# Attribute products of a gated message network: two half-height row groups with the bias added by VectorE, against full products with a row of ones

## The chip, the cores and the metric

The kernel runs on one core of one Trainium2 chip. The metric is the device time of one execution in microseconds (us), lower is better. TensorE is called PE here and its weight loads PEld; VectorE is DVE, ScalarE ACT, GpSimd POOL, SyncE SP.

## The reference, cut to what matters

Four graph layers run one after the other over 50,000 nodes of 256 values and 12,500 edges (src, dst, sorted by dst). The change lies in the third, whose per-edge part is this:

```python
ei = jnp.concatenate([x[src], edge_attr], axis=-1)        # 256 + 64 values
core = jnp.maximum(ei @ W1 + b1, 0.0) @ W2 + b2
gate = jax.nn.sigmoid(ei @ Wg + bg)
msg = gate * core
agg = jax.ops.segment_sum(msg, dst, num_segments=x.shape[0])
out = agg + x                                             # then layer norm, gamma, beta
```

The product of `ei` with W1 and with Wg has a part over the 256 values of the node (contraction 2 x 128) and a part over the 64 attributes of the edge (contraction 64). All arithmetic is float32. A layer norm follows, and then the first linear map and the silu of the fourth layer, which the same stage computes for the same rows.

## The kernel before, in words

The edges, padded, make T = 100 tiles of 128 rows. The program is a sequence of stages with a barrier between them; each stage is a block in which every engine has its own written-out instruction order, and engines meet only at semaphores. The weights are loaded once in `setup`, from a list of loads whose even entries go to SP's queue and whose odd ones go to ACT's.

The stage of the change is `mlp`. It takes G = 2 tiles per unit, so N = 50 units, in TURNS = 55 turns. In turn i, PE works in this order: `transposes(i + 1)` of gathered rows (L2445), `transposes_3(i - 3)` (L2509), `hidden(i)` (L2455, x by W1), `gate(i)` (L2464, x by Wg), `attributes(i)` (L2472 and L2474), `total(i - 1)` (L2499, the segment sum), `hidden_rows(i - 3)` (L2519, the next layer's linear map) and `core(i)` (L2486, relu by W2). PE takes its instructions in this order and waits where a semaphore isn't there yet.

`attributes` works as follows. The 64 attribute rows of a unit are loaded twice (L2349, two DMAs) into tile `A`, once in partitions 0 to 63 and once in 64 to 127. The weight tile `w_attr` holds W1's attribute part in the lower and Wg's in the upper partitions. Products for the hidden bank `hds` read the lower halves, those for the gate bank `gts` read the upper halves, and the code issues them in turn. One semaphore, `attr_made`, tells after the last of them that both banks are complete.

What follows a unit: ACT's `relu` (L2562) reads `hds`; DVE's `bias_gate` (L2663) adds bg to `gts` and writes the tile `GB`, which ACT's `tanh` (L2569) reads; DVE's `message` (L2668, L2672) joins core and gate; DVE's `join` (L2644 to L2655) and `third` (L2619 to L2629) with POOL's powers (L2405, L2412) are the two norms; ACT's `norm` (L2578) writes x3, `move_x` (L2546) and `move_x3` (L2555) empty the banks of the transposes, and `silu` (L2540) writes h, which SP stores (L2369). ACT's order in a turn is silu(i - 4), move_x(i + 1), move_x3(i - 3), relu(i), norm(i - 2), tanh(i). DVE's is bias_rows(i - 4) (L2599), bias_x2(i - 1) (L2606), third(i - 2), bias_gate(i), join(i - 1), message(i).

Every 128x256 float32 matmul appears in the trace as two records of PE (and two weight loads), so a group of 4 matmuls is "x8".

Of the kernel before, what the change touches and what calls it, by code (L numbers as in the profile page):

```python
# [7 lines left out]
P = 128  # L8
# [82 lines left out]
class Net:  # L91

    def __init__(self, nc, a, ctx, edge_ctx):
# [8 lines left out]
        assert T % 4 == 0 and T <= P and C == 2 and self.N < OFF_TABLE and 2 * self.DE == P  # L102
# [42 lines left out]
        self.w_attr = sb("w_attr", [2 * self.DE, D])  # L145
        self.w_g = sb("w_g", [P, C, D])
        self.w_m2 = sb("w_m2", [P, C, D])
# [148 lines left out]
def setup(net):  # L296
    nc, a, T, D, H, C, N, R = net.nc, net.a, net.T, net.D, net.H, net.C, net.N, net.R
    with Stage(nc) as st:
# [41 lines left out]
            (net.w_m1[:], chunks(a["wm1"][0:D, :])), (net.w_attr[0:net.DE, :], a["wm1"][D:D + net.DE, :]),  # L340
            (net.w_g[:], chunks(a["wg"][0:D, :])), (net.w_attr[net.DE:2 * net.DE, :], a["wg"][D:D + net.DE, :]),
# [1952 lines left out]
def mlp(net):  # L2294
# [8 lines left out]
    with Stage(nc) as st:  # L2303
        X = st.sb("g_x", [P, G, D], n=NB)
        A = st.sb("g_attr", [2 * DE, G * P], n=NB)
# [4 lines left out]
        GB = st.sb("g_gate_biased", [P, G, D])  # L2310
# [12 lines left out]
        bias = st.sb("g_bias", [P, 3, D])  # L2323
        got, attr_in, eq_in, x2_in = (st.sem(f"g_{n}", NB) for n in ("gathered", "attr_loaded", "eq_loaded", "x2_loaded"))
        ends_out, x3_out, h_out = (st.sem(f"g_{n}", 2) for n in ("ends_stored", "x3_stored", "h_stored"))
        (x2_bound, centred, bias_in, bias_ready, ends_in, scattered, tp_made, xt_ready, attr_made, relu_ready, gate_biased, tanh_ready, core_made,
         core_biased, msg_ready, summed, y_ready, chain1, var1, dev1, b_ready, z_ready, chain2, var2, dev2, shift2, x3_ready, x3t_made, x3t_ready,
         rows_made, rows_biased, h_ready) = (st.sem(f"g_{n}") for n in (
            "x2_bound_loaded", "centred", "bias_loaded", "bias_ready", "ends_loaded", "scattered", "transposed", "xt_ready", "hidden_and_gate_made", "relu_ready",
            "gate_biased", "tanh_ready", "core_made", "core_biased", "messages_ready", "summed", "y_ready", "chain1", "var1", "dev1", "x2_biased",  # L2330
# [13 lines left out]
        def _(sp):  # L2344
            def load(k):
                if k < N:
                    past(sp, attr_made, k - NB + 1)
                    for half in range(2):
                        sp.dma_start(A[k % NB][half * DE:(half + 1) * DE, :], a["edge_attr_t"][:, k * G * P:(k + 1) * G * P]).then_inc(attr_in[k % NB], 16)  # L2349
                    past(sp, summed, k - NB + 1)  # L2350
                    sp.dma_start(EQ[k % NB][:], net.eq_tab[k * G:(k + 1) * G, :, :].rearrange("g p e -> p g e")).then_inc(eq_in[k % NB], 16)
                    past(sp, b_ready, k - NB + 1)
                    past(sp, y_ready, k - NB + 1)
                    sp.dma_start(X2[k % NB][:], tiles(net.x2, k)).then_inc(x2_in[k % NB], 16)
# [15 lines left out]
            for i, name in enumerate(("bm2", "b_in", "bg")):  # L2370
# [17 lines left out]
        def _(gp):  # L2388
# [27 lines left out]
            def put(tab, index, buf):  # L2416
                nc.gpsimd.indirect_dma_start(tab, bass.IndirectOffsetOnAxis(index[:, 0:1], 0), buf[0:T, 0, :], None,
                                             bounds_check=R - 1, oob_is_err=False).then_inc(scattered, 16)
            for k in range(2):
# [18 lines left out]
        def _(pe):  # L2438
# [9 lines left out]
            def hidden(k):  # L2448
                if k < N:
                    xt = XT[k % 2]  # L2450
                    pe.wait_ge(xt_ready, k + 1)
                    past(pe, relu_ready, k)
                    for m in range(C):
                        for c in range(C):
                            nc.tensor.matmul(hds[:, m * G * P:(m + 1) * G * P], net.w_m1[:, c, m * P:(m + 1) * P], xt[:, c, :], start=m == 0 and c == 0, stop=False,  # L2455
                                             skip_group_check=True)

            def gate(k):
                if k < N:
                    xt = XT[k % 2]  # L2460
                    past(pe, gate_biased, k)
                    for g in range(G):
                        for c in range(C):
                            nc.tensor.matmul(gts[:, g * D:(g + 1) * D], xt[:, c, g * P:(g + 1) * P], net.w_g[:, c, :], start=g == 0 and c == 0, stop=False,  # L2464
                                             skip_group_check=True)

            def attributes(k):
                if k < N:
                    lo, hi = A[k % NB][0:DE, :], A[k % NB][DE:2 * DE, :]
                    pe.wait_ge(attr_in[k % NB], 32 * (k // NB + 1))  # L2470
                    for i in range(2):
                        nc.tensor.matmul(hds[:, i * G * P:(i + 1) * G * P], net.w_attr[0:DE, i * P:(i + 1) * P], lo, start=False, stop=True,  # L2472
                                         skip_group_check=True)
                        mm = nc.tensor.matmul(gts[:, i * D:(i + 1) * D], hi[:, i * P:(i + 1) * P], net.w_attr[DE:2 * DE, :], start=False, stop=True,  # L2474
                                              skip_group_check=True)
                    mm.then_inc(attr_made, 1)
# [45 lines left out]
            for i in range(TURNS):  # L2522
# [4 lines left out]
                attributes(i)  # L2527
                total(i - 1)
                hidden_rows(i - 3)
                core(i)  # L2530

        @block.scalar
        def _(act):
# [8 lines left out]
            def move_x(k):  # L2542
                if k < N:
                    act.wait_ge(tp_made, k + 1)
                    past(act, attr_made, k - 1)
# [11 lines left out]
            def relu(k):  # L2557
                if k < N:
                    act.wait_ge(attr_made, k + 1)
# [5 lines left out]
            def tanh(k):  # L2565
                if k < N:
                    act.wait_ge(gate_biased, k + 1)
                    past(act, msg_ready, k)
                    nc.scalar.activation(TH[:], GB[:], ACT.Tanh, scale=0.5).then_inc(tanh_ready, 1)  # L2569
# [21 lines left out]
        def _(dve):  # L2591
# [67 lines left out]
            def bias_gate(k):  # L2659
                if k < N:  # L2660
                    dve.wait_ge(attr_made, k + 1)
                    past(dve, tanh_ready, k)
# [416 lines left out]
```

## Time and profile before

| | us |
|---|---|
| three runs | 3853.01, 3860.62, 3858.97 |
| median | 3858.97 |
| profiled execution, time | 3853.01 |
| profiled execution, span from first to last instruction | 3851.2 |
| PE busy in the span | 3196.0 (83%) |
| DVE busy in the span | 2856.8 (74%) |
| mean granted TensorE clock | 0.915 |

The span is the stretch from the first to the last instruction of the profiled execution; its time is 1.8 us longer. Busy times are sums over the whole program, in which the stage `mlp` is the stretch from about 1796 to 2325 us. In the page's strip of 40 slices one slice is 96.3 us, so this stage is the 20th to the 24th digit and part of the 19th and 25th.

### The profile page before, as it was taken

How to read it: one execution, taken by the hardware profiler on the slowest of the kernel's cores; microseconds unless marked ns; L12 is line 12 of the kernel's file. 1: busy time of each engine (PE TensorE's matmuls, PEld its weight loads, DVE VectorE, ACT ScalarE, POOL GpSimd, SP SyncE). 2: the span in 40 equal slices, each digit the busy share in tenths (PEclk: the TensorE clock that was granted, in tenths of full speed). 3: DMA queues.
4: the chain of work that ended last, by engine and by line, in shares of the span. 5: the costliest groups of instructions: out<-in, count | busy, mean ns of one | idle time of the engine just before them, and what ended most of it. 6: DMA issues, size and time to landing. Idle time of an engine off the chain costs nothing. (4 is left out here: it accounts for less than half of the span.)

```text
span 3851.2 us, 56738 instructions
## 1 busy us (share of the span) xinstructions
PE 3196.0 (83%) x14868; PEld 2596.9 (67%) x14868; DVE 2856.8 (74%) x7940; ACT 1874.4 (49%) x5403; POOL 2098.0 (54%) x2117
## 2 busy tenths in 40 slices
PE   5999926688577799576999992799999999999875
PEld 4888825576465466344888871688878887878664
DVE  5666768699588466696888881698989898989742
ACT  3777715467333111132444430466666666666555
POOL 4766600376276566133443432567767676767567
PEclk8999968899799899756999996899999999999988
DMA  5888739544276233175444438887868686878665
GB/s 143 248 243 243 240 113 322 183 137 122 76 217 202 85 88 87 27 229 158 127 136 131 132 119 262 258 241 211 251 202 251 198 252 197 251 207 246 199 215 166
DMA packets 694612, 714.14 MB, mean 185 GB/s; under 512 B 74260, under 2 KB 648333, under 8 KB 693939
## 3 DMA queue, kind: packets, MB, share of 16 engines
q1 hardware_dynamic: 596204, 487.67, 40.9%
q0 software_dynamic: 68288, 181.26, 17.4%
q10 hardware_dynamic: 29802, 41.57, 3.2%
q8 instruction: 126, 2.06, 0.2%
q14 instruction: 192, 1.56, 0.1%
HBM read 431.18 MB, written 296.22 MB: 189 GB/s over the span
## 5 line engine op out<-in xcount | busy, mean ns | idle before, releaser
L614 POOL DMA_INDIRECT s_i_messages<-h,table_row x600 | 613.6, 1023 | 187.7 <-issue 160.6
L2812 PE MATMUL s_i_bank<-s_i_messages,s_i_equal 128*128 128x256 f32 x1200 | 361.0, 384 | 72.1 <-issue 36.8
L924 POOL TENSOR_TENSOR n_powers<-n_powers,neg_half 128x8 f32<-128x8 f32 (+3 forms) x164 | 268.2, 1635 | 231.9 <-DVE n_powers L889 149.6
L849 ACT ACTIVATE n_z<-gamma_bc,n_powers 128x256 f32<-128x256 f32 x320 | 174.8, 593 | 351.8 <-POOL n_powers L924 351.8
L808 PE MATMUL s_n_bank<-w,n_xt 128*128 128x256 f32 x1280 | 309.6, 386 | 21.8 <-DMA n_xt<-in_x_t 21.8
L826 PE MATMUL s_n_bank<-w_out,n_ht 128*128 128x256 f32 x1280 | 313.6, 389 | 6.6 <-ACT n_ht L836 6.2
L2849 DVE SCALAR_TENSOR_TENSOR s_i_y<-s_i_bank,s_i_scale,s_i_acc 128x256 f32<-128x256 f32 x600 | 285.7, 477 | 34.6 <-PE s_i_bank L2812 32.5
L817 PE MATMUL s_n_bank<-n_x3t,w_in 128*128 128x256 f32 x1280 | 304.8, 381 | 0.0
L808 PEld LDWEIGHTS s_n_bank<-w,n_xt 128*128 128x128 f32 x1280 | 247.7, 194 | 57.9 <-DMA n_xt<-in_x_t 22.9
L2812 PEld LDWEIGHTS s_i_bank<-s_i_messages,s_i_equal 128*128 128x128 f32 x1200 | 218.5, 193 | 99.2 <-issue 39.7
L826 PEld LDWEIGHTS s_n_bank<-w_out,n_ht 128*128 128x128 f32 x1280 | 247.9, 195 | 46.6 <-ACT n_ht L836 12.1
L817 PEld LDWEIGHTS s_n_bank<-n_x3t,w_in 128*128 128x128 f32 x1280 | 245.2, 192 | 34.3 <-ACT n_x3t L693 0.2
L614 POOL DMA_INDIRECT s_a_x<-in_x,index x200 | 197.7, 989 | 97.3 <-issue 54.0
L2099 PE MATMUL s_e_ps_qv<-w_qv,s_e_xt 128*128 128x512 f32 x400 | 189.9, 597 | 0.0
L2114 ACT ACTIVATE s_e_xt<-s_e_ps_t 128x512 f32<-128x512 f32 x100 | 59.7, 597 | 264.9 <-PE s_e_ps_t L2089 264.9
L680 ACT ACTIVATE n_squares<-n_u 128x256 f32<-128x256 f32 x320 | 130.3, 408 | 72.4 <-issue 62.4
L898 DVE TENSOR_SCALAR n_x<-n_z,n_small,n_powers 128x256 f32<-128x256 f32 x320 | 118.6, 413 | 44.0 <-POOL n_powers L924 30.3
L693 ACT ACTIVATE n_x3t<-s_n_bank 128x512 f32<-128x512 f32 x160 | 95.3, 596 | 113.0 <-PE s_n_bank L672 106.9
L857 ACT ACTIVATE n_w<-n_w,n_powers 128x256 f32<-128x256 f32 x320 | 142.8, 493 | 9.2 <-POOL n_powers L924 9.2
L2125 DVE TENSOR_TENSOR s_e_q<-s_e_ps_qv,s_e_bias 128x256 f32<-128x256 f32 x100 | 42.5, 425 | 134.4 <-PE s_e_ps_qv L2099 134.4
L614 POOL DMA_INDIRECT s_d_x<-in_x,index x100 | 98.4, 984 | 75.7 <-DVE s_d_y L2033 49.8
L614 POOL DMA_INDIRECT s_e_x<-x,table_row x100 | 94.5, 945 | 81.5 <-PE s_e_ps_t L2089 64.3
(444 smaller groups left out, 9058.0 us busy)
## 6 DMA issues: line engine op xcount, KB each, us to landing
h<-s_i_y SPq DMA_DIRECT2D x600, 128.0 KB, 3.8
n_xt<-in_x_t SPq DMA_DIRECT2D x160, 256.0 KB, 4.6
out<-n_w SPq DMA_DIRECT2D x160, 256.0 KB, 2.3
s_i_equal<-eq_tab SPq DMA_DIRECT2D x600, 64.0 KB
x<-s_x_rows SPq DMA_DIRECT2D x100, 256.0 KB
out<-s_a_hs SPq DMA_DIRECT2D x100, 128.0 KB
proj_dst<-s_a_hd SPq DMA_DIRECT2D x100, 128.0 KB
h<-s_h_rows SPq DMA_DIRECT2D x50, 256.0 KB, 3.9
```

Source lines behind the costliest of these rows:

```text
L614: return net.nc.gpsimd.indirect_dma_start(out, None, table, bass.IndirectOffsetOnAxis(index, 0))
L680: sq = self.nc.scalar.activation(self.squares[0][:, g, :], self.U[u][:, g, :], ACT.Square, scale=self.D ** -0.5, accum_out=self.S[u][:, g: ...
L808: mm = self.nc.tensor.matmul(self.pr[:, g * self.D:(g + 1) * self.D], self.XT[u][:, c, g * P:(g + 1) * P], self.net.w12[:, c, :], start=c ...
L817: mm = self.nc.tensor.matmul(self.hd[:, 2 * m * P:2 * (m + 1) * P], self.net.w_in[:, c, m * P:(m + 1) * P], self.X3T[:, c, :], start=c == ...
L826: mm = self.nc.tensor.matmul(self.op[:, g * self.D:(g + 1) * self.D], self.HT[:, m, g * P:(g + 1) * P], self.net.w_out[:, m, :], start=m = ...
L849: sc = self.nc.scalar.activation(self.Z[u][:, g, :], self.net.bc["gamma"][:], ACT.Identity, bias=v[:, 8 + g:9 + g], scale=v[:, 10 + g:11 + g])
L857: nm = self.nc.scalar.activation(self.W[u][:, g, :], self.W[u][:, g, :], ACT.Copy, scale=v[:, 14 + g:15 + g])
L898: nm = self.nc.vector.tensor_scalar(self.X3[u][:, g, :], self.Z[u][:, g, :], s[:, 24 + 2 * g:25 + 2 * g], v[:, 12 + g:13 + g], ALU.subtrac ...
L924: self.nc.gpsimd.tensor_tensor(v[:, 8 + b0:8 + b1], v[:, b0:b1], self.net.neg_half[:, 0:b1 - b0], ALU.pow).then_inc(self.powered, 1)
L2099: mm = nc.tensor.matmul(qvs[b][:, :], XT[b][:, c, :], net.w_qv[:, c, :], start=c == 0, stop=c == C - 1)
L2812: nc.tensor.matmul(banks[r % 4][:, 0:D], EQ[q % NM][:], M[q % NM][:], start=True, stop=True).then_inc(summed, 1)
L2849: V.scalar_tensor_tensor(Y[q % NY][:], banks[r % 4][:, 0:D], scale[:, s, t:t + 1], acc[:, t, :], ALU.mult, ALU.add).then_inc(added, 1)
```

## The change

The attribute products are no longer a step of their own. `hidden(i)` issues, for each half m, its two products over x and then one over the 64 attributes (`w_m1e`, contraction 64), and tells `hid_made`. `gate(i)` issues for each tile g its two products over x and then one over 65 rows: 64 attributes and a row of ones against `w_ge`, whose 65th row is bg. It tells `gate_made`. So the bias comes out of the product; `bias_gate` and the tile `GB` are gone, and `tanh` reads the bank. The attributes are loaded once. POOL writes the rows of ones at the stage's start. In PE's order `core(i)` comes ahead of `hidden_rows(i - 3)`. `setup` loads one entry more, which moves the entries behind it to the other queue.

```diff
--- before.py
+++ after.py
@@ -99,7 +99,7 @@
         self.H, self.DE = 8, a["edge_attr_t"].shape[0]
         D, H = self.D, self.H
...
@@ -142,8 +142,9 @@
...
         self.w_m1 = sb("w_m1", [P, C, D])
-        self.w_attr = sb("w_attr", [2 * self.DE, D])
+        self.w_m1e = sb("w_m1e", [self.DE, D])
         self.w_g = sb("w_g", [P, C, D])
+        self.w_ge = sb("w_ge", [self.DE + 1, D])
...
@@ -337,8 +338,9 @@
         loads = [
...
-            (net.w_m1[:], chunks(a["wm1"][0:D, :])), (net.w_attr[0:net.DE, :], a["wm1"][D:D + net.DE, :]),
-            (net.w_g[:], chunks(a["wg"][0:D, :])), (net.w_attr[net.DE:2 * net.DE, :], a["wg"][D:D + net.DE, :]),
+            (net.w_m1[:], chunks(a["wm1"][0:D, :])), (net.w_m1e[:], a["wm1"][D:D + net.DE, :]),
+            (net.w_g[:], chunks(a["wg"][0:D, :])), (net.w_ge[0:net.DE, :], a["wg"][D:D + net.DE, :]),
+            (net.w_ge[net.DE:net.DE + 1, :], a["bg"].unsqueeze(0)),
             (net.w_m2[:], chunks(a["wm2"])), (net.w_in[:], chunks(a["w_in_t"])), (net.w_out[:], chunks(a["w_out_t"])),
         ]
         loads += [(net.bc[n][:], a[n].partition_broadcast(P)) for n in net.bc_names]
@@ -2302,12 +2304,11 @@
     N = T // G
     with Stage(nc) as st:
         X = st.sb("g_x", [P, G, D], n=NB)
-        A = st.sb("g_attr", [2 * DE, G * P], n=NB)
+        A = st.sb("g_attr", [DE + 1, G * P], n=NB)
         EQ = st.sb("g_equal", [P, G, P], n=NB)
...
         RL = st.sb("g_relu", [P, C, G * P])
-        GB = st.sb("g_gate_biased", [P, G, D])
...
@@ -2320,14 +2321,14 @@
...
         EF = st.sb("g_ends", [T, 2, D])
-        bias = st.sb("g_bias", [P, 3, D])
+        bias = st.sb("g_bias", [P, 2, D])
         got, attr_in, eq_in, x2_in = (st.sem(f"g_{n}", NB) for n in ("gathered", "attr_loaded", "eq_loaded", "x2_loaded"))
...
         tps, hds, gts, crs, sums, t3s, hhs = st.ps("g_bank", 7)
         TURNS = N + 5
@@ -2344,9 +2345,8 @@
         def _(sp):
             def load(k):
                 if k < N:
-                    past(sp, attr_made, k - NB + 1)
-                    for half in range(2):
-                        sp.dma_start(A[k % NB][half * DE:(half + 1) * DE, :], a["edge_attr_t"][:, k * G * P:(k + 1) * G * P]).then_inc(attr_in[k % NB], 16)
+                    past(sp, gate_made, k - NB + 1)
+                    sp.dma_start(A[k % NB][0:DE, :], a["edge_attr_t"][:, k * G * P:(k + 1) * G * P]).then_inc(attr_in[k % NB], 16)
                     past(sp, summed, k - NB + 1)
                     sp.dma_start(EQ[k % NB][:], net.eq_tab[k * G:(k + 1) * G, :, :].rearrange("g p e -> p g e")).then_inc(eq_in[k % NB], 16)
                     past(sp, b_ready, k - NB + 1)
@@ -2367,7 +2367,7 @@
                 if 0 <= k < N:
                     sp.wait_ge(h_ready, k + 1)
                     sp.dma_start(tiles(net.h, k), HH[k % 2][:]).then_inc(h_out[k % 2], 16)
-            for i, name in enumerate(("bm2", "b_in", "bg")):
+            for i, name in enumerate(("bm2", "b_in")):
                 sp.dma_start(bias[:, i, :], a[name].partition_broadcast(P)).then_inc(bias_in, 16)
             for k in range(2):
                 load(k)
@@ -2416,6 +2416,8 @@
             def put(tab, index, buf):
                 nc.gpsimd.indirect_dma_start(tab, bass.IndirectOffsetOnAxis(index[:, 0:1], 0), buf[0:T, 0, :], None,
                                              bounds_check=R - 1, oob_is_err=False).then_inc(scattered, 16)
+            for n in range(NB):
+                nc.gpsimd.memset(A[n][DE:DE + 1, :], 1.0).then_inc(ones_ready, 1)
             for k in range(2):
                 get(k)
             for i in range(TURNS):
@@ -2447,33 +2449,28 @@
 
             def hidden(k):
                 if k < N:
-                    xt = XT[k % 2]
+                    xt, at = XT[k % 2], A[k % NB]
                     pe.wait_ge(xt_ready, k + 1)
+                    pe.wait_ge(attr_in[k % NB], 16 * (k // NB + 1))
                     past(pe, relu_ready, k)
                     for m in range(C):
+                        out = hds[:, m * G * P:(m + 1) * G * P]
                         for c in range(C):
-                            nc.tensor.matmul(hds[:, m * G * P:(m + 1) * G * P], net.w_m1[:, c, m * P:(m + 1) * P], xt[:, c, :], start=m == 0 and c == 0, stop=False,
-                                             skip_group_check=True)
+                            nc.tensor.matmul(out, net.w_m1[:, c, m * P:(m + 1) * P], xt[:, c, :], start=c == 0, stop=False)
+                        mm = nc.tensor.matmul(out, net.w_m1e[:, m * P:(m + 1) * P], at[0:DE, :], start=False, stop=True)
+                    mm.then_inc(hid_made, 1)
 
             def gate(k):
                 if k < N:
-                    xt = XT[k % 2]
-                    past(pe, gate_biased, k)
+                    xt, at = XT[k % 2], A[k % NB]
+                    past(pe, tanh_ready, k)
+                    pe.wait_ge(ones_ready, NB)
                     for g in range(G):
+                        out = gts[:, g * D:(g + 1) * D]
                         for c in range(C):
-                            nc.tensor.matmul(gts[:, g * D:(g + 1) * D], xt[:, c, g * P:(g + 1) * P], net.w_g[:, c, :], start=g == 0 and c == 0, stop=False,
-                                             skip_group_check=True)
-
-            def attributes(k):
-                if k < N:
-                    lo, hi = A[k % NB][0:DE, :], A[k % NB][DE:2 * DE, :]
-                    pe.wait_ge(attr_in[k % NB], 32 * (k // NB + 1))
-                    for i in range(2):
-                        nc.tensor.matmul(hds[:, i * G * P:(i + 1) * G * P], net.w_attr[0:DE, i * P:(i + 1) * P], lo, start=False, stop=True,
-                                         skip_group_check=True)
-                        mm = nc.tensor.matmul(gts[:, i * D:(i + 1) * D], hi[:, i * P:(i + 1) * P], net.w_attr[DE:2 * DE, :], start=False, stop=True,
-                                              skip_group_check=True)
-                    mm.then_inc(attr_made, 1)
+                            nc.tensor.matmul(out, xt[:, c, g * P:(g + 1) * P], net.w_g[:, c, :], start=c == 0, stop=False)
+                        mm = nc.tensor.matmul(out, at[:, g * P:(g + 1) * P], net.w_ge[:], start=False, stop=True)
+                    mm.then_inc(gate_made, 1)
 
             def core(k):
                 if k < N:
@@ -2524,10 +2521,9 @@
                 transposes_3(i - 3)
                 hidden(i)
                 gate(i)
-                attributes(i)
                 total(i - 1)
+                core(i)
                 hidden_rows(i - 3)
-                core(i)
 
         @block.scalar
         def _(act):
@@ -2542,7 +2538,7 @@
             def move_x(k):
                 if k < N:
                     act.wait_ge(tp_made, k + 1)
-                    past(act, attr_made, k - 1)
+                    past(act, gate_made, k - 1)
                     nc.scalar.activation(XT[k % 2][:].rearrange("p c e -> p (c e)"), tps[:, :], ACT.Copy).then_inc(xt_ready, 1)
 
             def move_x3(k):
@@ -2556,7 +2552,7 @@
 
             def relu(k):
                 if k < N:
-                    act.wait_ge(attr_made, k + 1)
+                    act.wait_ge(hid_made, k + 1)
                     past(act, core_made, k)
                     for m in range(C):
                         mv = nc.scalar.activation(RL[:, m, :], hds[:, m * G * P:(m + 1) * G * P], ACT.Relu, bias=net.cols[:, 1, m:m + 1])
@@ -2564,9 +2560,9 @@
 
             def tanh(k):
                 if k < N:
-                    act.wait_ge(gate_biased, k + 1)
+                    act.wait_ge(gate_made, k + 1)
                     past(act, msg_ready, k)
-                    nc.scalar.activation(TH[:], GB[:], ACT.Tanh, scale=0.5).then_inc(tanh_ready, 1)
+                    nc.scalar.activation(TH[:].rearrange("p g d -> p (g d)"), gts[:, :], ACT.Tanh, scale=0.5).then_inc(tanh_ready, 1)
 
             def norm(k):
                 if 0 <= k <= N:
@@ -2656,12 +2652,6 @@
                     zed.then_inc(centred, 1)
                     ch.close()
 
-            def bias_gate(k):
-                if k < N:
-                    dve.wait_ge(attr_made, k + 1)
-                    past(dve, tanh_ready, k)
-                    V.tensor_tensor(GB[:], two(gts), bias[:, 2:3, :].broadcast_to([P, G, D]), ALU.add).then_inc(gate_biased, 1)
-
             def message(k):
                 if k < N:
                     dve.wait_ge(core_made, k + 1)
@@ -2670,7 +2660,7 @@
                     dve.wait_ge(tanh_ready, k + 1)
                     past(dve, summed, k - 1)
                     V.scalar_tensor_tensor(M[k % 2][:], TH[:], 1.0, CB[:], ALU.add, ALU.mult).then_inc(msg_ready, 1)
-            dve.wait_ge(bias_in, 48)
+            dve.wait_ge(bias_in, 32)
             V.tensor_scalar(bias[:, 0, :], bias[:, 0, :], 0.5, None, ALU.mult).then_inc(bias_ready, 1)
             V.tensor_scalar(net.w_m2[:], net.w_m2[:], 0.5, None, ALU.mult).then_inc(bias_ready, 1)
             dve.wait_ge(bias_ready, 2)
@@ -2678,7 +2668,6 @@
                 bias_rows(i - 4)
                 bias_x2(i - 1)
                 third(i - 2)
-                bias_gate(i)
                 join(i - 1)
                 message(i)
 
```

## Rows read from the trace of the kernel before

**Rows 1.** The page: busy us (share of the span) and instructions by engine.

```profile
PE 3196.0 (83%) x14868; PEld 2596.9 (67%) x14868; DVE 2856.8 (74%) x7940; ACT 1874.4 (49%) x5403; POOL 2098.0 (54%) x2117
```

**Rows 2.** Busy us (xcount): PE, PEld, DVE, ACT, POOL; granted clock, DMA share, GB/s.

```profile
1830.00:2290.00 460.00, 458.34 (x2407) 382.55 (x2406) 371.23 (x976) 186.46 (x371) 184.63 (x230) 1.00 0.44 132
```

**Rows 3.** Waits, 1800 to 2330 us: waiter, releaser: us, times, longest us.

```profile
ACT s_g_relu L2562 <- PE s_g_bank L2474: 82.9, 49, 4.9
...
PEld s_g_bank L2486 <- ACT s_g_relu L2562: 1.9, 3, 1.3
...
PE s_g_bank L2499 <- DVE s_g_messages L2672: 1.2, 1, 1.2
```

**Rows 4.** PE timeline, one turn near 2055 us: start, us, line, count.

```profile
2052.59 0.38 PE L2464 MATMUL s_g_bank<-w_g,s_g_xt 128*128 128x256 f32 x1
2052.90 0.48 PE L2472 MATMUL s_g_bank<-s_g_attr,w_attr 64*128 64x256 f32 x1
2052.91 0.48 PE L2474 MATMUL s_g_bank<-w_attr,s_g_attr 64*128 64x256 f32 x1
2053.22 0.38 PE L2472 MATMUL s_g_bank<-s_g_attr,w_attr 64*128 64x256 f32 x1
...
2053.65 0.38 PE L2472 MATMUL s_g_bank<-s_g_attr,w_attr 64*128 64x256 f32 x1
...
2053.97 1.13 PE L2499 MATMUL s_g_bank<-s_g_messages,s_g_equal 128*128 128x256 f32 x4
2054.93 1.89 PE L2519 MATMUL s_g_bank<-w_in,s_g_x3t 128*128 128x256 f32 x8
2056.66 1.89 PE L2486 MATMUL s_g_bank<-w_m,s_g_relu 128*128 128x256 f32 x8
2058.39 0.60 PE L2445 MATMUL s_g_bank<-ident,s_g_x 128*128 128x128 f32 x4
...
2059.26 1.89 PE L2455 MATMUL s_g_bank<-s_g_xt,w_m 128*128 128x256 f32 x8
```

**Rows 5.** The same order 23 turns earlier: the start of one `hidden`.

```profile
1831.39 1.89 PE L2455 MATMUL s_g_bank<-s_g_xt,w_m 128*128 128x256 f32 x8
```

**Rows 6.** PEld timeline, 2292 us and the tail; in brackets idle before.

```profile
2292.12 0.18 PEld L2472 LDWEIGHTS s_g_bank<-s_g_attr,w_attr 64*128 64x128 f32 x1 [0.33 <-issue]
...
2315.88 0.36 PEld L2509 LDWEIGHTS s_g_bank<-ident,s_g_x 100*128 100x128 f32 x2
```

**Rows 7.** PE in order of time, same tail.

```profile
2299.37 1.10 PE L2499 MATMUL s_g_bank<-s_g_messages,s_g_equal 128*128 128x256 f32 x4 [1.17 <-DVE s_g_messages L2672]
...
2314.27 1.99 PE L2519 MATMUL s_g_bank<-w_in,s_g_x3t 128*128 128x256 f32 x8 [1.17 <-ACT s_g_x3t L2555]
2316.10 0.34 PE L2509 MATMUL s_g_bank<-ident,s_g_x 100*128 100x100 f32 x2
```

**Rows 8.** PEld timeline, an attribute load in the turn of rows 4.

```profile
2053.22 0.19 PEld L2472 LDWEIGHTS s_g_bank<-s_g_attr,w_attr 64*128 64x128 f32 x1
```

**Rows 9.** DVE, ACT and SP's queue in that turn.

```profile
2051.90 0.72 ACT L2540 ACTIVATE s_g_h<-s_g_hidden,real 128x512 f32<-128x512 f32 x1 [5.39 <-DMA h<-s_g_h]
...
2054.08 0.84 ACT L2562 ACTIVATE s_g_relu<-s_g_bank,cols 128x256 f32<-128x256 f32 x2 [0.49 <-PE s_g_bank L2474]
...
2055.14 0.75 DVE L2644 SCALAR_TENSOR_TENSOR s_g_y<-s_g_x,real,s_g_bank 128x512 f32<-128x512 f32 x1 [0.36 <-PE s_g_bank L2499]
...
2056.37 0.47 SPq L2369 DMA_DIRECT2D h<-s_g_h  x1
...
2058.59 0.69 DVE L2668 TENSOR_TENSOR s_g_core<-s_g_bank,s_g_bias 128x512 f32<-128x512 f32 x1 [0.65 <-PE s_g_bank L2486]
```

**Rows 10.** PE at the stage's first `core`.

```profile
1812.91 1.99 PE L2486 MATMUL s_g_bank<-w_m,s_g_relu 128*128 128x256 f32 x8 [0.94 <-ACT s_g_relu L2562]
```

**Rows 11.** `setup`: a memset of POOL, and PE waiting for the last load.

```profile
0.98 0.21 POOL L361 MEMSET ident<- 128x128 f32 x1
...
20.03 1.09 PE L388 MATMUL s_setup_bank<-ident,w1x 128*128 128x128 f32 x4 [1.81 <-DMA cols<-in_bm]
```

More of the change, by code:

```diff
@@ L101, in __init__ @@
         self.C = C = D // P
-        assert T % 4 == 0 and T <= P and C == 2 and self.N < OFF_TABLE and 2 * self.DE == P
+        assert T % 4 == 0 and T <= P and C == 2 and self.N < OFF_TABLE
         dram = lambda name, shape, dt=F32: nc.dram_tensor(name, shape, dt).ap()
@@ L2322, in mlp @@
         EF = st.sb("g_ends", [T, 2, D])
-        bias = st.sb("g_bias", [P, 3, D])
+        bias = st.sb("g_bias", [P, 2, D])
         got, attr_in, eq_in, x2_in = (st.sem(f"g_{n}", NB) for n in ("gathered", "attr_loaded", "eq_loaded", "x2_loaded"))
         ends_out, x3_out, h_out = (st.sem(f"g_{n}", 2) for n in ("ends_stored", "x3_stored", "h_stored"))
-        (x2_bound, centred, bias_in, bias_ready, ends_in, scattered, tp_made, xt_ready, attr_made, relu_ready, gate_biased, tanh_ready, core_made,
+        (x2_bound, centred, bias_in, bias_ready, ones_ready, ends_in, scattered, tp_made, xt_ready, hid_made, relu_ready, gate_made, tanh_ready, core_made,
          core_biased, msg_ready, summed, y_ready, chain1, var1, dev1, b_ready, z_ready, chain2, var2, dev2, shift2, x3_ready, x3t_made, x3t_ready,
          rows_made, rows_biased, h_ready) = (st.sem(f"g_{n}") for n in (
-            "x2_bound_loaded", "centred", "bias_loaded", "bias_ready", "ends_loaded", "scattered", "transposed", "xt_ready", "hidden_and_gate_made", "relu_ready",
-            "gate_biased", "tanh_ready", "core_made", "core_biased", "messages_ready", "summed", "y_ready", "chain1", "var1", "dev1", "x2_biased",
+            "x2_bound_loaded", "centred", "bias_loaded", "bias_ready", "ones_ready", "ends_loaded", "scattered", "transposed", "xt_ready", "hidden_made", "relu_ready",
+            "gate_made", "tanh_ready", "core_made", "core_biased", "messages_ready", "summed", "y_ready", "chain1", "var1", "dev1", "x2_biased",
             "z_ready", "chain2", "var2", "dev2", "shift2", "x3_ready", "x3t_made", "x3t_ready", "rows_made", "rows_biased", "h_ready"))
```

## The prediction

> **What bounds the kernel now.** The page comes first: PE is busy for 83% of the span, DVE for 74% [rows 1]. These are averages over stages, so the next view is the busy time by stretch. In the middle of `mlp`, from 1830 to 2290 us, PE is busy for 458.34 of 460 us at a granted clock of 1.00, its upper level (2.4 GHz), DVE for 371.23 (81%), ACT for 186.46 and POOL for 184.63 [rows 2]. A busy PE may still wait in disguise, so the waits were read: PE's matmuls waited 1.2 us for the messages in the whole stage, and its weight loads 1.9 us for relu [rows 3]. ACT waited 82.9 us for the attribute products and costs nothing by it, as ACT is idle for more than half of the time. This stage is bound by PE's own instruction stream.
>
> The timeline of PE then gives the turn. `hidden` starts at 1831.39 and, 23 turns later, at 2059.26 [rows 4, 5]: 227.87 / 23 = 9.907 us a turn. It is made of slots. `hidden_rows` puts 8 records into 2056.66 - 2054.93 = 1.73 us, so a record of 256 columns takes 0.216 us of PE. A turn has 36 such records with 128 rows (8 each in `hidden`, `gate`, `hidden_rows`, `core`, 4 in `total`): 7.78 us. The two sets of transposes take 2059.26 - 2058.39 = 0.87. The attribute products are 8 records in 4 slots: L2472 starts at 2052.90 and L2474 at 2052.91, in the other half of the rows, so two run side by side: 0.86 us. That makes 9.51; the missing 0.40 lies around the attribute products. From the last `gate` record (2052.59) to the first attribute record is 0.31 instead of 0.216, from that to the second 0.32, and from the last attribute record (2053.65) to `total` 0.32 again; `total` needs 2054.93 - 2053.97 = 0.96 for 4 records, 0.10 more than 4 x 0.216 [rows 4]. So each change of PE from 128-row to 64-row products or back costs 0.10 of waiting and 0.10 of a weight load that nothing hides, 0.20 us. The load's row shows it too: idle 0.33 us before it, by nothing but issue [rows 6]. 7.78 + 0.87 + 0.86 + 0.40 = 9.91: the turn is explained.
>
> **The change, part by part.**
>
> *The pair is split.* The same 8 records remain (2 matmuls with 64 rows, 2 with 65, two records each), each now alone: 8 slots instead of 4, so 4 x 0.216 = +0.863 us a turn. That fewer rows make no shorter record is in [rows 4]: 0.38 us each for 64 and for 128 rows.
>
> *The switches.* `hidden` now goes 128 rows, 64, 128, 64, and then `gate` starts with 128: 4 changes instead of 2, +0.40 us a turn. The 65-row products of `gate` are unlike any row of this stage. The nearest has 100 rows: at 2315.88 its weights load while the 128-row products started at 2314.27 still run, and its product starts at 2316.10, 1.83 us after them [rows 6, 7], which is 8 x 0.216 and one first load of 0.10. So 100 rows beside 128 cost no change. Bounds: below, a single 64-row product needs no further change (+0 for this term, or even -0.40 if the old ones go as well); above, 65 rows switch like 64, 8 changes instead of 2, +1.20. I take +0.40: the 64-row form is the measured one, and 65 is nearer to 100, which cannot fit in one half either.
>
> *Weight loads among the single products.* At 2053.22 a load of L2472 runs beside the product of L2472 of the same time, in the same rows [rows 4, 8]; the next product follows after 0.22. So loads stay hidden, +0. The Trainium skill, "TensorE: Matmul & The Clock Gate", Part 3 (Packing small matmuls), says that a weight load overlaps a running matmul only when it goes to another row group. By that rule single products would each show their load, and the sum would be the 3950 us of the third rival below. This trace disagrees: 128-row records follow at 0.216 us with 0.19 us of load inside.
>
> *`bias_gate` goes*: 0.69 us of DVE a turn, by L2668, which has the same shape and operands of the same kinds [rows 9]. DVE has 19% idle and PE doesn't wait for it, so this is worth nothing. If DVE were the bound it would be 50 x 0.69 = 34 us. The row of ones rides in the 65-row product at no slot of its own. `tanh` reads the bank instead of `GB`, behind which only `gate` of the next turn waits, several us later. One attribute DMA of two goes from SP's queue a turn, also unwaited for.
>
> *Order.* A new turn would be, from its start: transposes to 0.87, `hidden` to 4.26 (1.73 + 0.86 + 4 x 0.20), `gate` to 6.85, `total` to 7.71, `core` to 9.44, `hidden_rows` to 11.17. `core` waits for relu, and in ACT's order silu(i - 4), two moves and relu stand ahead of it. silu waits for h of two units earlier to have been stored: in the turn shown it starts at 2051.90 after such a wait, and h's store is issued at 2056.37, behind `total` [rows 9]. The store before that one was issued a turn earlier, at 2046.46, so it took 5.4 us to be known. In the new turn the store is issued at about 9.3, by the same distance from `total`, and is known at 3.5 of the next. silu and the two moves take 2054.08 - 0.49 - 2051.90 = 1.7 us and relu 0.84, so relu ends at 6.0, 1.7 us ahead of `core`. DVE: `join` starts at 2055.14 and is over 0.65 before L2668 at 2058.59 [rows 9], so it takes 2.8 us; from 7.9 to 10.7, and two steps of `message` at 0.69 end at 12.1, 0.9 into the next turn, where `total` needs them at 6.85. `bias_rows` then has `hidden_rows` just done. Nothing on PE's path is late; next in line is this relu, with 1.7 us of room. A store that lands later than usual by more than that would show there; I allow 0 to 5 us in the stage for it.
>
> *Ends.* At the first `core` PE waited 0.94 us for relu [rows 10], which is now told two products earlier: about -1. In the tail `total` waited 1.17 us for the last message [rows 7], and `core` now comes 1.73 us earlier: about -1. POOL's three memsets stand ahead of the first gather, for which PE waits; a 128x128 memset takes 0.21 us [rows 11], so 0.2 to 0.6. `setup` has one load more, and the others change queues; PE waits there until 20.03 for the last, so -1 to +1, taken as 0. Together -2.
>
> Sum: 50 x (0.863 + 0.40) = 63.2, less 2, +61 us. On the profiled execution (span 3851.2, time 3853.0) this gives 3914; it is the fastest of the three runs, 6.0 below their median, so on the median 3859 + 61 = 3920.
>
> **The rivals.**
>
> *No further switches.* If single 64-row products cost no more changes than the two of now, the term is 0.863 alone: 50 x 0.863 - 2 = +41, 3900 us; if they need none at all, 50 x (0.863 - 0.40) - 2 = +21, 3880 us. For it: the old cost was seen only with both halves at work. Against it: the waiting of 0.10 stands before any second-half product starts.
>
> *65 rows switch as well.* 8 changes a turn: 50 x (0.863 + 1.20) - 2 = +101, 3960 us. Against it the row with 100 rows, which is a single one, in the tail.
>
> *Loads show.* Each of the 8 single records waits 0.10 us for its weights. Two of the 8 (the first behind each change to 64 rows) are in the sum already; the other 6 add 0.60: 50 x (0.863 + 0.40 + 0.60) - 2 = +91, 3950 us. Against it [rows 4, 8].
>
> *Faster: relu and `message` set the end.* hid_made comes before `gate`, `core` before `hidden_rows`, and DVE is rid of 0.69 us a turn. If PE's turn were padded by waits for ACT or DVE, the earlier signals would shorten it. It decides when such waits exceed the 1.26 us that PE gains a turn; they are 1.9 + 1.2 us in the whole stage. If the split products also cost nothing (the records' ends are modelled, so the overlap might be one of the record only), the time would be 3859 - 3 = 3856 us, no measurable change; with the padding and 50 x 0.69 it would be 3824. The start times, 4 slots for 8 records, speak against both.
>
> **How the numbers follow.** Forecast (single slots, 4 switches): 0.80. No further switches: 0.08. 65 rows switch, or loads show: 0.07 together. The cases of no cost: 0.03 for no change, 0.02 for faster. The remaining terms give the forecast its width: 0 to 5 us for late relus, 1 for `setup`, and the spread of the three runs of 7.6 us. With the first rival taken in at the lower end: 3898 to 3934. That leaves out about 0.12 and the far ends of the noise. A measurement here tells about 0.2% (8 us) from no change; all of the slower cases lie beyond it: faster 0.02, same 0.03, slower 0.95.
>
> **What would show each step.** `hidden` to `hidden` 11.17 us in the new timeline (10.77 under the first rival, 11.97 under the second). The 64-row records alone, each pair of them with 0.10 of idle before, an extra 0.10 behind its first, and the same on the way back to 128 rows; none around the 65-row ones. PE as busy as now from 1830 to the end of the stage, DVE's share down from 81% to about 65% (371.23 less 46 x 0.69, over the longer turns). PE's wait for relu still a few us. The prediction is wrong if the turn stays at 9.9 us, if PE waits in front of `core` for more than 0.2 us a turn, or if other stages move by more than a few us.

## The result and the profile after

The changed kernel takes 3918.65 us (median of 4 runs, 3917.25 to 3924.81), the kernel before 3856.73 (4 runs, 3853.01 to 3860.62); three further runs of the changed kernel took 3918.85 to 3920.14. The ratio is 1.0163, with a 95% interval of 1.0148 to 1.0177: 57 to 68 us slower. The profiled execution of the changed kernel has a span of 3924.5 us and is the longest of its runs (3924.81), that of before was the shortest of its own, so the two spans differ by more than the medians do.

Busy time by stretch in the changed kernel, in the middle of `mlp` (columns as in [rows 2]):

```profile
1830.00:2350.00 520.00, 520.00 (x2422) 411.31 (x2421) 338.10 (x938) 195.16 (x372) 173.69 (x231) 1.00 0.37 111
```

PE has no idle time at all at the upper clock level (2.4 GHz), DVE fell from 81% to 65% (338.10 / 520). The timeline of PE, one turn of the changed kernel and the start of the next:

```profile
2065.93 0.60 PE L2447 MATMUL s_g_bank<-ident,s_g_x 128*128 128x128 f32 x4
2066.37 0.60 PE L2506 MATMUL s_g_bank<-ident,s_g_x 128*128 128x128 f32 x4
2066.81 1.03 PE L2459 MATMUL s_g_bank<-s_g_xt,w_m 128*128 128x256 f32 x4
2067.77 0.70 PE L2460 MATMUL s_g_bank<-s_g_attr,w_m1e 64*128 64x256 f32 x2
2068.39 1.13 PE L2459 MATMUL s_g_bank<-s_g_xt,w_m 128*128 128x256 f32 x4
2069.45 0.70 PE L2460 MATMUL s_g_bank<-s_g_attr,w_m1e 64*128 64x256 f32 x2
2070.08 1.13 PE L2471 MATMUL s_g_bank<-w_g,s_g_xt 128*128 128x256 f32 x4
2071.05 0.60 PE L2472 MATMUL s_g_bank<-w_ge,s_g_attr 65*128 65x256 f32 x2
2071.48 1.03 PE L2471 MATMUL s_g_bank<-w_g,s_g_xt 128*128 128x256 f32 x4
2072.34 0.60 PE L2472 MATMUL s_g_bank<-w_ge,s_g_attr 65*128 65x256 f32 x2
2072.78 1.03 PE L2496 MATMUL s_g_bank<-s_g_messages,s_g_equal 128*128 128x256 f32 x4
2073.64 1.89 PE L2483 MATMUL s_g_bank<-w_m,s_g_relu 128*128 128x256 f32 x8
2075.37 1.89 PE L2516 MATMUL s_g_bank<-w_in,s_g_x3t 128*128 128x256 f32 x8
2077.10 0.60 PE L2447 MATMUL s_g_bank<-ident,s_g_x 128*128 128x128 f32 x4
...
2077.97 1.03 PE L2459 MATMUL s_g_bank<-s_g_xt,w_m 128*128 128x256 f32 x4
```

From `hidden` to `hidden` it is 2077.97 - 2066.81 = 11.16 us, against 9.91 [rows 4, 5]. The reading is by start times. Two 64-row records (L2460) last from 2067.77 to 2068.39, 0.62 us, where two slots are 0.43. The four 128-row records before them take 2067.77 - 2066.81 = 0.96 instead of 0.86, and those behind, from 2068.39 to 2069.45, take 1.06. From `hidden` to the first 65-row record there are 16 records: 3.46 us at 0.216, and 2071.05 - 2066.81 = 4.24 pass, so 0.78 for four changes. The 65-row ones (L2472) take 2071.48 - 2071.05 = 0.43, two slots exactly, and leave their neighbours alone. The loads tell the same (PEld, idle before it in brackets):

```profile
2056.60 0.29 PEld L2460 LDWEIGHTS s_g_bank<-s_g_attr,w_m1e 64*128 64x128 f32 x2 [0.33 <-issue]
2057.23 0.73 PEld L2459 LDWEIGHTS s_g_bank<-s_g_xt,w_m 128*128 128x128 f32 x4 [0.33 <-issue]
2058.29 0.29 PEld L2460 LDWEIGHTS s_g_bank<-s_g_attr,w_m1e 64*128 64x128 f32 x2 [0.33 <-issue]
2058.91 0.73 PEld L2471 LDWEIGHTS s_g_bank<-w_g,s_g_xt 128*128 128x128 f32 x4 [0.33 <-issue]
2059.67 0.41 PEld L2472 LDWEIGHTS s_g_bank<-w_ge,s_g_attr 65*128 65x128 f32 x2
```

Four loads a turn find the 0.33 us of idle that two had before [rows 6], each at a change between 64 and 128 rows; the load for 65 rows has none.

**The stage's ends.** From the last indirect store of the stage ahead (1793.10 before, 1797.14 after) to `mlp`'s own last one (2324.14 and 2394.64) the stage takes 531.0 and 597.5 us, +66.5. Of this, 48 turns from the second `hidden` to the last are +60.0 (473.4 and 533.35), the tail from there +0.6, and the start +5.9. Most of the last is in the first turn, told below. The rest of the program differs by 7 us between these two executions (73.3 - 66.5), of the size of the spread of one kernel's runs (7.6 us before). A second execution of the changed program (after_again, below) bears this out: its stage, from 1789.59 to 2383.93, takes 594.3 us, +63.3 against before, with a span of 3913.6, so its rest is 0.9 us shorter than before.

### The profile page after: what moved, and what is told of

The parts are those of the page before. It is cut to its first block and busy times, and to the rows that moved or that the text cites. A ratio compares the mean times of both kernels' runs of the same rounds, so it can differ in the third digit from the quotient of the medians.

```text
span 3924.5 us, 56642 instructions
## 1 busy us (share of the span) xinstructions
PE 3261.1 (83%) x14868; PEld 2626.7 (67%) x14868; DVE 2815.4 (72%) x7890; ACT 1882.4 (48%) x5403; POOL 2087.1 (53%) x2120
## 5 line engine op out<-in xcount | busy, mean ns | idle before, releaser
L2405 POOL TENSOR_TENSOR s_g_small<-s_g_small,neg_half 128x2 f32<-128x2 f32 (+1 forms) x51 | 43.7, 857 | 243.2 <-DVE s_g_small L2648 243.2
L2640 DVE SCALAR_TENSOR_TENSOR s_g_y<-s_g_x,real,s_g_bank 128x512 f32<-128x512 f32 x50 | 37.3, 747 | 179.5 <-PE s_g_bank L2496 179.5
L2536 ACT ACTIVATE s_g_h<-s_g_hidden,real 128x512 f32<-128x512 f32 x50 | 36.1, 722 | 251.0 <-DVE s_g_hidden L2595 175.8
```

## The experiments

Ten kernels were run, each in turns with the kernel before. Turns are read from `hidden` to `hidden` in the middle of the stage. "Slots" are the places of 0.216 us that the attribute products of a turn fill one after the other, "changes" the times a turn that PE goes from 128-row (or 65-row) to 64-row products or back.

| kernel | slots | changes | turn, us | median, us | ratio to before (95%) |
|---|---|---|---|---|---|
| before | 4 | 2 | 9.91 | 3855 to 3857 | |
| after_again | 8 | 4 | 11.16 | 3920.12 | 1.0171 (1.0157 to 1.0185) |
| rows65_both | 8 | 0 | 10.39 | 3883.97 | 1.0070 (1.0057 to 1.0084) |
| adjacent64 | 8 | 2 | 10.77 | 3902.26 | 1.0122 (1.0106 to 1.0137) |
| gate64 | 8 | 8 | 11.94 | 3961.44 | 1.0273 (1.0259 to 1.0287) |
| pair_one_half | 8 | 2 | 10.77 | 3896.09 | 1.0103 (1.0088 to 1.0119) |
| before_no_bias | 4 | 2 | 9.91 | 3856.99 | 1.0002 (0.9993 to 1.0011) |
| after_dve_kept | 8 | 4 | 11.16 | 3921.66 | 1.0170 (1.0156 to 1.0184) |
| before_core_first | 4 | 2 | 10.05 | 3862.64 | 1.0017 (1.0008 to 1.0026) |
| attr_first | 4 | 2 | 9.90 | 3853.35 | 0.9998 (0.9989 to 1.0007) |
| pair_grouped | 4 | 2 | 9.91 | 3858.04 | 1.0002 (0.9993 to 1.0011) |

**The changed kernel again.** No edit.

> The changed kernel once more, beside its neighbours of this call. The theory of slots and switches (0.216 us for each of 4 further slots, 0.20 us for each of 2 further changes between 128-row and 64-row products) expects turns of 11.17 us and about 62 us over the kernel before. The start of the stage decides about the rest: the first turn ran with a granted clock of half for longer in the first profile of this kernel than in that of the kernel before; if that is chance of the moment, this profile's first turn may be shorter by up to 4 us.

Measured: turns of 11.16, 65 us over the kernel before on its chip. The first `hidden` to the second took 9.02 us here and 13.81 in the first profile of the same program. The PE timeline of this second execution, at its first unit:

```profile
1803.79 1.91 PE L2459 MATMUL s_g_bank<-s_g_xt,w_m 128*128 128x256 f32 x4
1805.63 0.70 PE L2460 MATMUL s_g_bank<-s_g_attr,w_m1e 64*128 64x256 f32 x2
1806.26 1.13 PE L2459 MATMUL s_g_bank<-s_g_xt,w_m 128*128 128x256 f32 x4
```

and of the first one:

```profile
1811.31 1.91 PE L2459 MATMUL s_g_bank<-s_g_xt,w_m 128*128 128x256 f32 x4
1813.15 1.22 PE L2460 MATMUL s_g_bank<-s_g_attr,w_m1e 64*128 64x256 f32 x2
1814.30 2.07 PE L2459 MATMUL s_g_bank<-s_g_xt,w_m 128*128 128x256 f32 x4
```

The first four records take 1.84 us in both, against 0.96 later in the stage. In the second execution PE then runs at its upper level; in the first the two 64-row records still take 1.15 us. The granted clock over 13 us of each, from 0.7 us behind the first `hidden`, is 0.57 in the first (1812 to 1825) and 0.96 in the second (1804.48 to 1817.48). PE was busy all the time in both. So 4.8 us of the first profile's stage (13.81 - 9.02) are a late rise of the clock, which an execution of one and the same program can have or not have. Two of the profiles below show it too, with 13.59 us (adjacent64) and 16.16 us (gate64) from the first `hidden` to the second; the profiles of kernels that keep the old step `attributes` have 7.05 to 10.19. Whether the changed order makes a late rise likelier stays open.

**The changes of row count taken away.** The 65th weight row is zero.

```diff
-        self.w_m1e = sb("w_m1e", [self.DE, D])
+        self.w_m1e = sb("w_m1e", [self.DE + 1, D])
...
-                        mm = nc.tensor.matmul(out, net.w_m1e[:, m * P:(m + 1) * P], at[0:DE, :], start=False, stop=True)
+                        mm = nc.tensor.matmul(out, net.w_m1e[:, m * P:(m + 1) * P], at[:, :], start=False, stop=True)
```

> The changed kernel with 65 rows in the attribute products of hidden too; the 65th weight row is zero, so nothing of the result changes. Slots and switches: 65 rows sit with the 128-row products, so all 4 switches go and the 8 slots stay: 11.17 - 4 x 0.20 = 10.37 us a turn, 40 us below the changed kernel and about 22 above the kernel before. The rival that the gap belongs to small row counts as such (65 rows pay like 64) expects no difference to the changed kernel.

Measured: 36 us less than the changed kernel beside it, and the turn 0.78 us shorter. One more row of contraction makes the products of `hidden` cheaper. PE's timeline:

```profile
2052.18 1.03 PE L2461 MATMUL s_g_bank<-s_g_xt,w_m 128*128 128x256 f32 x4
2053.04 0.60 PE L2462 MATMUL s_g_bank<-s_g_attr,w_m1e 65*128 65x256 f32 x2
2053.48 1.03 PE L2461 MATMUL s_g_bank<-s_g_xt,w_m 128*128 128x256 f32 x4
```

0.86 and 0.43 us from start to start: no waiting is left. A change costs 0.78 / 4 = 0.195 us. What the turn of this kernel still has over the one before, 0.48 us, is about the 4 slots less the old 0.40 (0.46). That makes 24 us in 50 turns. The expectation was 22, and 29 were measured between the medians, with an interval of 22 to 32; its profiled stage (1793.09 to 2349.53) is 25.4 us longer than before, so the other 4 are not shown to belong to the change.

**Half of the changes.**

```diff
                     for m in range(C):
-                        out = hds[:, m * G * P:(m + 1) * G * P]
                         for c in range(C):
...
-                        mm = nc.tensor.matmul(out, net.w_m1e[:, m * P:(m + 1) * P], at[0:DE, :], start=False, stop=True)
+                    for m in range(C):
+                        mm = nc.tensor.matmul(hds[:, m * G * P:(m + 1) * G * P], net.w_m1e[:, m * P:(m + 1) * P], at[0:DE, :], start=False, stop=True,
+                                              skip_group_check=True)
```

> The changed kernel with the two 64-row products of hidden side by side, behind its four 128-row ones. Slots and switches: 2 changes instead of 4, 10.77 us a turn, 20 us below the changed kernel. The rival that each 64-row product pays its own 0.40, wherever it stands, expects no difference.

Measured: 18 us less than the changed kernel, turn 10.77. PE's timeline:

```profile
2055.44 1.13 PE L2461 MATMUL s_g_bank<-s_g_attr,w_m1e 64*128 64x256 f32 x4
2056.50 1.13 PE L2473 MATMUL s_g_bank<-w_g,s_g_xt 128*128 128x256 f32 x4
```

Four 64-row records in a row take 2056.50 - 2055.44 = 1.06 us, 0.20 more than four slots; in the changed kernel each two of them take 0.19 more than their two slots. The cost belongs to the change, not to the 64-row product.

**More changes.**

```diff
-                        mm = nc.tensor.matmul(out, at[:, g * P:(g + 1) * P], net.w_ge[:], start=False, stop=True)
+                        mm = nc.tensor.matmul(out, at[0:DE, g * P:(g + 1) * P], net.w_ge[0:DE, :], start=False, stop=True)
```

> The changed kernel with 64 rows in gate's attribute products as well; the bias bg is left out of the computation. Slots and switches: 4 further changes, 11.17 + 0.80 = 11.97 us a turn, 40 us above the changed kernel. If 65 rows had paid already, no difference.

Measured: 41 us more, turn 11.94, so 0.78 / 4 = 0.195 again. A single row decides between 64 and 65:

```profile
2052.57 0.70 PE L2472 MATMUL s_g_bank<-w_ge,s_g_attr 64*128 64x256 f32 x2
2053.19 1.13 PE L2471 MATMUL s_g_bank<-w_g,s_g_xt 128*128 128x256 f32 x4
```

**The pair alone.**

```diff
-        self.w_attr = sb("w_attr", [2 * self.DE, D])
+        self.w_attr = sb("w_attr", [self.DE, 2 * D])
...
-                    lo, hi = A[k % NB][0:DE, :], A[k % NB][DE:2 * DE, :]
+                    lo, hi = A[k % NB][0:DE, :], A[k % NB][0:DE, :]
```

> The kernel before with both kinds of attribute products reading the lower 64 partitions, in the same order and with the same 2 changes of row count, so that no two stand in different halves. It does the splitting of the pair alone. Slots: 8 instead of 4, 9.91 + 0.86 = 10.77 us a turn, 43 us over the kernel before. If the pair only looks parallel in the records, no difference. If single products show their weight loads (0.10 each for the 6 that are not first behind a change), 11.4 us and 73 over.

Measured: 40 us over the kernel before, turn 10.77. PE's timeline of this kernel:

```profile
2055.05 0.70 PE L2472 MATMUL s_g_bank<-s_g_attr,w_attr 64*128 64x256 f32 x2
2055.59 0.59 PE L2474 MATMUL s_g_bank<-w_attr,s_g_attr 64*128 64x256 f32 x2
2056.02 0.59 PE L2472 MATMUL s_g_bank<-s_g_attr,w_attr 64*128 64x256 f32 x2
2056.45 0.59 PE L2474 MATMUL s_g_bank<-w_attr,s_g_attr 64*128 64x256 f32 x2
2056.97 1.13 PE L2499 MATMUL s_g_bank<-s_g_messages,s_g_equal 128*128 128x256 f32 x4
```

The two kinds now follow each other at 0.43 us for two records. So the pair of [rows 4] was parallel in time too, and single loads stay hidden.

**VectorE's step alone, both ways.** Taken out of the kernel before:

```diff
-                    act.wait_ge(gate_biased, k + 1)
+                    act.wait_ge(attr_made, k + 1)
...
-                bias_gate(i)
```

> The kernel before without bias_gate: tanh reads the bank, and the bias bg is left out of the computation. It takes 0.69 us of VectorE out of each turn and does nothing else. The theory that PE's stream sets the turn expects 9.91 us a turn and no difference (within 2 us). The rival that VectorE or the chain to the messages sets it expects up to 34 us less.

Put back into the changed kernel:

```diff
+            def bias_gate(k):
+                if k < N:
+                    dve.wait_ge(gate_made, k + 1)
+                    past(dve, tanh_ready, k)
+                    V.tensor_tensor(GB[:], two(gts), bias[:, 1:2, :].broadcast_to([P, G, D]), ALU.add).then_inc(gate_biased, 1)
```

> The changed kernel with a VectorE step of 0.69 us put back between gate and tanh (it adds one more bias row, b_in, to the gate, which the reference does not). PE's stream sets the turn: 11.17 us, no difference to the changed kernel. If the relief of VectorE had hidden part of the cost, the turn is longer, by up to 0.69 us (34 us in all).

Measured: 9.91 and 11.16 us a turn, as without the edit; 1.0002 against the kernel before, and 3921.66 beside 3920.12 and 3918.65 of the changed kernel. The step has no price in the turn of either kernel, and none that the medians tell; the rival's 34 us are far outside.

**PE's order alone.**

```diff
                 total(i - 1)
+                core(i)
                 hidden_rows(i - 3)
-                core(i)
```

> The kernel before with core ahead of hidden_rows in PE's order. The forecast gave this move about 1 us at the stage's tail (PE's wait of 1.17 us for the last message) and nothing in the turns: 9.91 us a turn and 0 to 2 us less in all. The rival: core then stands only 1.2 us behind relu's signal and waits for it in each turn; in this kernel relu is told after the attribute products, 0.96 us before total ends, and takes 0.84 us, so 0 to 0.3 us a turn, up to 15 us more.

Measured: the expectation of no change in the turn was wrong, its rival right: 10.05 us a turn, +0.15, and 6 us between the medians, with a ratio whose interval lies above 1 (1.0008 to 1.0026). The gain at the tail came as expected: from the last `hidden` to the last store it takes 34.4 us instead of 35.6. PE's timeline, relu in ACT's, and the first load of `core` in PEld's:

```profile
2054.74 1.13 PE L2499 MATMUL s_g_bank<-s_g_messages,s_g_equal 128*128 128x256 f32 x4
2055.74 1.99 PE L2486 MATMUL s_g_bank<-w_m,s_g_relu 128*128 128x256 f32 x8
2057.58 1.89 PE L2519 MATMUL s_g_bank<-w_in,s_g_x3t 128*128 128x256 f32 x8
```

```profile
2054.85 0.84 ACT L2562 ACTIVATE s_g_relu<-s_g_bank,cols 128x256 f32<-128x256 f32 x2 [0.90 <-PE s_g_bank L2474]
```

```profile
2055.74 1.59 PEld L2486 LDWEIGHTS s_g_bank<-w_m,s_g_relu 128*128 128x128 f32 x8 [0.28 <-ACT s_g_relu L2562]
```

`total` would let `core` go at 2055.70, relu is done at 2055.69, and `core`'s first weights, which hold relu's output, can't be loaded ahead: the load starts at 2055.74 with the product's own record, and the 8 records take 1.84 instead of 1.73. PE's rows have no idle time in them; the wait for relu stands in the row of the load alone.

**The combination.** Attributes paired as before, but first in `attributes(i)`, `hidden(i)`, `gate(i)`, `total(i - 1)`, `core(i)`, `hidden_rows(i - 3)`, with relu on `hid_made`:

```diff
+                attributes(i)
                 hidden(i)
                 gate(i)
-                attributes(i)
                 total(i - 1)
+                core(i)
                 hidden_rows(i - 3)
-                core(i)
```

> A combination of the two kernels: the attribute products stay paired in the two halves with DVE's bias step, as before, but stand ahead of hidden and gate; so hidden is complete two steps before core and can signal relu as in the changed kernel, and core goes ahead of hidden_rows. Slots and switches: 4 slots, 2 changes, 9.91 us a turn as before; the 0.147 us a turn that PE lost in the kernel before with core first is gone; 1 us less at the tail. Expected 0 to 2 us below the kernel before, so no difference that five rounds can tell. If a change of row count costs less between transposes and hidden than inside the accumulation, the turn is up to 0.4 us shorter.

Measured: 9.90 us a turn, ratio 0.9998, no difference. PE's timeline:

```profile
2050.24 0.60 PE L2512 MATMUL s_g_bank<-ident,s_g_x 128*128 128x128 f32 x4
2050.77 0.48 PE L2475 MATMUL s_g_bank<-s_g_attr,w_attr 64*128 64x256 f32 x1
```

The second set of transposes takes 0.53 us here before the first 64-row record; in the changed kernel, where a 128-row record follows, it takes 0.44 (2066.37 to 2066.81). The signal ahead of `gate` does remove the 0.15 us, and the changes cost as much between transposes and `hidden` as inside. This is no faster version. One that made the changes once for two units could save about 0.2 us a turn, 10 us in all, by the measured 0.195; that is an estimate. It would need the banks of two units at once and wasn't tried.

**The order within the pair.**

```diff
                     for i in range(2):
                         nc.tensor.matmul(hds[:, i * G * P:(i + 1) * G * P], net.w_attr[0:DE, i * P:(i + 1) * P], lo, start=False, stop=True,
                                          skip_group_check=True)
+                    for i in range(2):
                         mm = nc.tensor.matmul(gts[:, i * D:(i + 1) * D], hi[:, i * P:(i + 1) * P], net.w_attr[DE:2 * DE, :], start=False, stop=True,
```

> The kernel before with the four attribute records of the hidden bank issued first and then the four of the gate bank, still in different halves, instead of taking turns. It asks what made the 4 slots. If PE may run an instruction of the other half past several of the first half, the turn stays at 9.91 us. If records start in the order of issue, only the neighbours at the seam can run side by side: 7 slots, 9.91 + 3 x 0.216 = 10.55 us a turn, 32 us over the kernel before.

Measured: 1.0002, and still 4 slots, 9.91 us a turn. PE's timeline:

```profile
2058.14 0.48 PE L2472 MATMUL s_g_bank<-s_g_attr,w_attr 64*128 64x256 f32 x1
2058.15 0.48 PE L2475 MATMUL s_g_bank<-w_attr,s_g_attr 64*128 64x256 f32 x1
2058.46 0.38 PE L2472 MATMUL s_g_bank<-s_g_attr,w_attr 64*128 64x256 f32 x1
2058.47 0.38 PE L2475 MATMUL s_g_bank<-w_attr,s_g_attr 64*128 64x256 f32 x1
```

The first record of the upper half starts 0.01 us after the first of the lower half, though three more of the lower half are issued ahead of it. The expectation from the order of issue fails.

## Why the prediction was right, point by point

**Bound by PE's stream: right.** PE was busy for all of the 520 us, and VectorE's step was worth nothing in two kernels, in either direction.

**The split pair: right.** Forecast +0.863 us a turn. pair_one_half, which does it alone, has 10.77 - 9.91 = 0.86.

**The switches: right in number and size.** Forecast 2 more at 0.20, +0.40. Taking 4 away, taking 2 away and adding 4 gave 0.195 each (0.78 / 4, 0.39 / 2, 0.78 / 4). The rival of no further switches would have had a turn of 10.77; it was 11.16.

**65 rows like 128: right.** The nearest row had 100 rows; gate64 and rows65_both put the boundary between 64 and 65 for this order of work.

**Loads stay hidden: right.** The loads of the 65-row products go to the same rows as the products that run, and still the records follow at 0.216 us, as do the single 64-row ones behind the first. The rule of the Trainium skill, "TensorE: Matmul & The Clock Gate", Part 3 (Packing small matmuls), that a load overlaps a running matmul only in another row group, doesn't hold in these traces.

**Order: right for this kernel; most turns had more room than forecast.** relu was to end 6.0 us into the turn, 1.7 ahead of `core`. In the turn shown above ACT's timeline has it from 2070.19 to 2071.03, that is 5.1 into a turn that begins at 2065.93, 2.6 ahead:

```profile
2067.45 0.72 ACT L2536 ACTIVATE s_g_h<-s_g_hidden,real 128x512 f32<-128x512 f32 x1 [5.03 <-DVE s_g_hidden L2595]
...
2070.19 0.84 ACT L2558 ACTIVATE s_g_relu<-s_g_bank,cols 128x256 f32<-128x256 f32 x2 [1.04 <-PE s_g_bank L2460]
```

silu started at 1.5 and not at 3.5, since the store of h was there sooner than the one case from which the forecast took 5.4 us; relu then waited only for PE. So it is in 33 turns between 1830 and 2350 us. In 12 others silu waits for the store of h after all, up to 7.12 us:

```profile
2114.18 0.72 ACT L2536 ACTIVATE s_g_h<-s_g_hidden,real 128x512 f32<-128x512 f32 x1 [7.12 <-DMA h<-s_g_h]
...
2115.77 0.84 ACT L2558 ACTIVATE s_g_relu<-s_g_bank,cols 128x256 f32<-128x256 f32 x2
```

That turn begins at 2110.58 and its `core` at 2118.29: silu starts 3.6 us into it and relu ends at 6.0, 1.7 ahead of `core`, just as forecast. PE lost nothing in either kind of turn. What the forecast didn't see is that the same move costs 0.15 us a turn without the signal ahead of `gate`. The allowance of 0 to 5 us wasn't needed.

**Ends: the sum of -2 was mis-sized.** The first unit gained what was said, where the clocks are alike: 9.02 us against 8.92 from first to second `hidden`, with 1.26 added, so -1.2. The tail, from the last `hidden`, is +0.6 with one turn's 1.26 in it, so -0.7; `total` still waits 0.42 us of its 1.17 [rows 7]. In the second execution of the same program the tail takes 37.8 us instead of 36.2, so even that sign isn't steady. The memsets take more than the 0.2 to 0.6 allowed:

```profile
1800.58 0.80 POOL L2420 MEMSET s_g_attr<- 1x256 f32 x3 [2.44 <-POOLq L50]
1801.55 1.02 POOL L616 DMA_INDIRECT s_g_x<-x,table_row  x1 [0.17 <-issue]
```

0.97 us stand between their start and the first gather, though POOL came to them 0.7 us sooner, so that from the last store of the stage ahead the gather is only 0.28 us later. But the first `hidden` starts 14.17 us behind that store, and 14.20 in the second execution, where it was 13.15: +1.0, of which the sum had 0.2 to 0.6. What delays the gathered rows by the other 0.7 no run here isolates. `setup`'s wait for the last load ended at 20.28 instead of 20.03 [rows 11], and at 19.95 in the second execution. So the ends gave less than the -2 of the forecast: of the stage's 66.5 us, 4.8 are the late clock and 62.8 the turns (50 x 1.255, the difference before rounding to 11.16 and 9.91), which leaves -1.1; in the second execution 63.3 - 62.8 leaves +0.5.

Forecast +61; 57 to 68 measured, 62 between the medians. The turns carry it, with 62.8 us where 63.2 stood; the ends were off by 1 to 2.5 us the other way. One sum of the rivals doesn't come out either: 3856 less 50 x 0.69 is 3821.5 and not 3824, which changes no chance.

## What to carry to other kernels

Where a tensor engine is busy without a gap, count start to start in the timeline: slots, and what is lost around each change of the row count; the busy share shows neither. In this kernel a product of 64 rows was worth having only beside another one in the other half; alone among 128-row products it cost full slots and two changes, and a 65th row of zeros was then cheaper. Taking work off an engine that the bound one never waits for bought nothing here, while a signal moved ahead of the next product is what made the new order free.

## What the runs showed of the hardware

- A change between 64-row and 128-row float32 products cost 0.195 us, of which about 0.10 is waiting and 0.10 a weight load that isn't hidden; the same between 64 rows and the transposes (attr_first). The split into waiting and load is read from the starts and from the load's row; the 0.195 is what the runs measured. 65 rows cost none, nor did the one case of 100 rows [rows 6, 7].
- Products in the two halves of the rows ran side by side also when all of one half were issued ahead of the other (0.01 us apart at 2058.14).
- A `core` whose weights were written just in time lost a load of 0.11 us, and 0.15 in all, with no idle time shown on PE (before_core_first).
- The clock rose late at the stage's start in one of two executions of one program: the granted clock over 13 us was 0.57 or 0.96 with PE busy throughout, and the first unit took 13.81 or 9.02 us.
